# Two copies of a recurrent chunk on ScalarE, and two weight loads at another place in the queue

### What is the reference?

```python
# recurrent part: 16 heads of 64, after the projections r, k, v, the gate g and the decay d
def step(S, inp):
    r_t, k_t, v_t, d_t = inp
    kv = k_t[..., :, None] * v_t[..., None, :]
    y = jnp.einsum('bhi,bhij->bhj', r_t, S + u[None, :, :, None] * kv)
    return (d_t[..., None] * S + kv, y)
# y: normalized per head, times g, times W_o

# branch: for l in (0, 1), x is (2048, 1024)
q, k, v = split(shift_token(x) @ wqkv[l], 3)          # 1024 x 1536
q, k = rotary_xpos(l2norm(q) * qs, l2norm(k) * ksc)
x = x + local_attention(q, k, v) @ wo[l]              # 512 x 1024
h = layernorm(shift_token(x)) @ w1[l]                 # 1024 x 2*2730
x = x + (a * gelu(g)) @ w2[l]                         # 2730 x 1024
```

### What does the change do?

In `phase2` the copy to `kkt` and the cast to `Sbf` are done by ScalarE; the matmuls of y and of the update, and the first write to `stp`, wait for ScalarE's semaphore accordingly. In `phase4` the loads of layer 1's `wq_lo` and `wo` are issued in layer 0's GEGLU, after the last w1 matmuls and ahead of the first w2 load, and no longer at the start of layer 1's attention. The w2 loads no longer wait for the stores of h4.

```diff
-            p.emit("vector", lambda v: v.tensor_copy(kkt, pw0b[:, 0:1024]), waits=[(sm, None)], incs=[(sv, 1)])
-            kkt_done = sv.n
-            p.emit("vector", lambda v: v.tensor_copy(Sbf, Sst), waits=[(sv, None), (sm, None)],
-                   incs=[(sv, 1)])
+            p.emit("scalar", lambda sc: sc.activation(kkt, pw0b[:, 0:1024], AF.Copy),
+                   waits=[(sm, None)], incs=[(sa, 1)])
+            kkt_done = sa.n
+            p.emit("scalar", lambda sc: sc.activation(Sbf, Sst, AF.Copy),
+                   waits=[(sv, None), (sm, None)], incs=[(sa, 1)])
+            sbf_done = sa.n
...
-                p.emit("tensor", ymm, waits=[(sv, aev_done), (s_v[sl_], s_v[sl_].n)] +
+                p.emit("tensor", ymm, waits=[(sv, aev_done), (sa, sbf_done), (s_v[sl_], s_v[sl_].n)] +
...
-                    waits=[(sv, kkt_done)], incs=[(sm, 1)])
+                    waits=[(sa, kkt_done)], incs=[(sm, 1)])
...
-                    waits=[(sm, u_done)], incs=[(sv, 1)])
+                    waits=[(sm, u_done), (sa, sbf_done)], incs=[(sv, 1)])
...
-            if l > 0:
-                p.emit("gpsimd", lambda gp, l=l: gp.dma_start(
-                    out=self.wq_lo.rearrange("p (g n) -> p g n", g=3),
-                    in_=d["wqkv"][l].rearrange("(g p) n -> p g n", p=128)[:, 5:8, :]),
-                    waits=[(sm, None), (sv, None)], incs=[(sgw, 16)])
-                p.emit("gpsimd", lambda gp, l=l: gp.dma_start(
-                    out=wo_sb2.rearrange("p (g n) -> p g n", g=4),
-                    in_=d["wo"][l].rearrange("(g p) n -> p g n", p=128)),
-                    waits=[], incs=[(sgw, 16)])
...
             h4st_t = [sh4st[0].n, sh4st[1].n]
+            if l == 0:
+                p.emit("gpsimd", lambda gp: gp.dma_start(
+                    out=self.wq_lo.rearrange("p (g n) -> p g n", g=3),
+                    in_=d["wqkv"][1].rearrange("(g p) n -> p g n", p=128)[:, 5:8, :]),
+                    waits=[(sm, None), (sv, None)], incs=[(sgw, 16)])
+                p.emit("gpsimd", lambda gp: gp.dma_start(
+                    out=self.wo2.rearrange("p (g n) -> p g n", g=4),
+                    in_=d["wo"][1].rearrange("(g p) n -> p g n", p=128)),
+                    waits=[], incs=[(sgw, 16)])
...
-                    waits=[(sm, None), (sv, None), (sh4st[0], h4st_t[0]), (sh4st[1], h4st_t[1])],
+                    waits=[(sm, None), (sv, None)],
```

### What did one profiled run look like?

One profiled execution on the slowest core, in us unless ns is written; L12 is line 12 of the kernel. 1 busy time (PEld: TensorE's weight loads), 2 busy tenths in 40 slices (PEclk: granted clock), 3 DMA queues, 4 the chain that ended last, 5 costly groups with the idle time before them and its releaser, 6 DMA issues.

```text
span 4572.6 us, 40140 instructions; the slowest of 8 cores (4535.6 to 4572.6 us)
## 1 busy us (share of the span) xinstructions
PE 2379.6 (52%) x11904; PEld 1128.6 (25%) x11904; DVE 1895.8 (41%) x4429; ACT 857.2 (19%) x1814; POOL 66.2 (1%) x60
## 2 busy tenths in 40 slices
PE   1444555577121153454454798664454446797850
PEld 0222322333111121121111343331121112343320
DVE  4555445564577712423435321122433444321243
ACT  2232323333000011221221111001122222111010
POOL 0000000000000000000000000000000000000000
PEclk9665656678555586666556899887556557898975
DMA  5100000301311132000011221431000030223224
GB/s 123 46 11 10 10 10 19 56 28 46 79 46 46 36 93 26 0 1 0 1 26 35 42 68 56 102 69 8 0 1 0 1 51 13 52 62 77 79 76 167
DMA packets 181684, 190.83 MB, mean 42 GB/s; under 512 B 77696, under 2 KB 139520, under 8 KB 181440
## 3 DMA queue, kind: packets, MB, share of 16 engines
q1 hardware_dynamic: 139648, 131.67, 9.3%
q0 software_dynamic: 41824, 56.59, 8.1%
HBM read 184.00 MB, written 60.82 MB: 54 GB/s over the span
## 4 chain that ended last, share of the span: by engine, by line
PE 44%; DVE 26%; issue 9%; ACT 9%; DMA 8%; DVEq 1%; POOL 1%; SPq 0%; ACTq 0%; POOLq 0%
PE ps L1360 12%; PE ps L1430 7%; PE ps L1051 4%; ACT arena_b L1158 4%; PE pw L1151 4%; DVE arena_b L440 3%; PE pw L589 3%; PE ps L521 2%; DMA arena_b<-w2p 2%; DMA arena_f<-s_d 2%; PE ps L409 2%; PE pw L1222 2%; PE pw L1177 2%; DVE arena_f L784 2%; PE pw L886 1%
## 5 line engine op out<-in xcount | busy, mean ns | idle before, releaser
L1360 PE MATMUL ps<-arena_b 128*128 128x512 bf16 x2816 | 641.8, 392 | 70.3 <-DVE arena_b L1375 70.2
L1360 PEld LDWEIGHTS ps<-arena_b 128*128 128x128 bf16 x2816 | 281.6, 100 | 436.5 <-issue 126.3
L1430 PE MATMUL ps<-arena_b 128*128 128x512 bf16 x1408 | 313.4, 386 | 108.1 <-DMA arena_b<-w2p 108.1
L1163 DVE TENSOR_TENSOR arena_b<-arena_b,arena_f 128x128 bf16<-128x128 bf16 x448 | 130.5, 292 | 508.2 <-ACT arena_b L1158 507.2
L1375 DVE SCALAR_TENSOR_TENSOR arena_b<-ps,arena_f,arena_b 128x512 bf16<-128x512 f32 x176 | 131.6, 751 | 483.5 <-ACT arena_b L1370 428.3
L1151 PE MATMUL pw<-arena_b 64*128 64x128 bf16 (+1 forms) x448 | 185.5, 419 | 281.3 <-ACT arena_b L1158 279.9
L1051 PE MATMUL ps<-arena_b 128*128 128x512 bf16 x768 | 186.4, 402 | 169.7 <-DVE arena_b L1039 137.9
L1158 ACT ACTIVATE arena_b<-pw 128x128 bf16<-128x128 f32 (+1 forms) x448 | 195.3, 438 | 394.3 <-PE pw L1151 394.2
L1370 ACT ACTIVATE arena_b<-ps,arena_f 128x512 bf16<-128x512 f32 x176 | 121.0, 687 | 555.4 <-PE ps L1360 555.3
L1430 PEld LDWEIGHTS ps<-arena_b 128*128 128x128 bf16 x1408 | 139.6, 99 | 281.9 <-issue 121.8
L440 DVE SCALAR_TENSOR_TENSOR arena_b<-arena_f 128x256 bf16<-128x256 f32 x320 | 153.2, 479 | 100.0 <-ACT arena_f L435 100.0
(11 more groups left out here) (177 smaller groups left out, 3215.5 us busy)
## 6 DMA issues: line engine op xcount, KB each, us to landing
h_d<-arena_b SPq DMA_DIRECT2D x176, 128.0 KB, 1.8
arena_b<-h_d SPq DMA_DIRECT2D x16, 1408.0 KB, 6.5
arena_f<-x SPq DMA_DIRECT2D x32, 512.0 KB, 4.8
arena_b<-w1p POOLq DMA_DIRECT2D x4, 3072.0 KB, 24.1
arena_b<-w2p POOLq DMA_DIRECT2D x4, 2816.0 KB, 24.1
arena_b<-w1p POOLq DMA_DIRECT2D x4, 2560.0 KB, 28.6
arena_b<-rq_d SPq DMA_DIRECT2D x16, 512.0 KB, 5.0
s_d<-arena_f SPq DMA_DIRECT2D x16, 512.0 KB, 2.6
```

Source lines behind the costliest of these rows:

```text
L1163: p.emit("vector", lambda v, ab_=ab_, oo=oo, mko=mko, msk=msk: v.tensor_tensor(ab_[:, oo + mko: oo + mko + 128], ab_[:, oo + mko: oo + mko ...
L1360: last = t.matmul(pb.ap()[:], wb[:, k * 1536 + (2 * pi + agi) * 128: k * 1536 + (2 * pi + agi) * 128 + 128], z1[:, k * T + tt4 * 512: k * ...
L1430: last = t.matmul(pb.ap()[:], wb2[:, k * C + ctO * 128: k * C + ctO * 128 + 128], hs[:, k * 512:(k + 1) * 512], start=(k == 0), stop=(k == ...
```

### How fast was the old version?

| | |
|---|---|
| timed runs, slowest core | 4586.48 and 4765.18 us (median 4675.83) |
| the profiled execution's own time | 4574.14 us |
| its span | 4572.6 us (cores: 4535.6 to 4572.6) |
| PE (TensorE matmul) busy | 2379.6 us, 52% |
| DVE (VectorE) busy | 1895.8 us, 41% |
| ACT (ScalarE) busy | 857.2 us, 19% |
| POOL (GpSimd) busy | 66.2 us, 1% |
| granted TensorE clock, mean | 0.70 of full speed |
| chain that ended last | PE 44%, DVE 26%, issue 9%, ACT 9%, DMA 8% |

### Did it help?

The edit saved 0.59% of the run time.

The changed kernel takes 4567.86 us in the median, the kernel before 4592.25 us. Both medians take in slow executions, in which some cores ran at a lower granted clock, and every ratio here is of the others alone. The ratio is 0.9941, with a 95% interval from 0.9921 to 0.996: about 27 us less (0.0059 x 4592), between 18 and 36. It is a small gain, but clear of the noise, and lies inside 2%. The predicted 4562 us, with a range from 4540 to 4605, holds it.

The account below looks back on a forecast made before the run. VectorE was taken to set the chunk loop's pace. From the profiled 4574 us, 18 us off for chunks and 14 - 10 - 4 = 0 for loads and wait, allowing a few us for a timed run: 4562 us, range 4540 to 4605.

Parts of the forecast that it names:

- The recurrent chunks: Chunk loop of phase2: two copies leave VectorE, masking starts 1.13 us sooner per chunk, 16 chunks save 18 us.
- one reading: Chunk loop: VectorE works almost without a gap and sets the pace of 16 chunks, some 27 us each.
- The loads ahead of w2: Layer 0's GEGLU in phase4: 2176 KB queued ahead of the first w2 load cost 14 us.
- a lower price of 10 and an upper one of 22 us: Cost of 2176 KB ahead of w2: 10 us by the attention's return, up to 22 by the w2 load's rate.
- The loads gone from the attention: Start of layer 1's attention: without two loads the wait falls from 29.94 to 21.23 us, with issues about 10 us.
- The dropped wait: The w2 loads in phase4 no longer wait for the h4 stores: some 2 us back in each layer.
- The rival: Whole kernel near 4590 us: loads cost 22 us, return 8.7; late matmuls eat most of 18 us; no separate chance.

### Why was the prediction right although its terms were off?

The main cause of the gain of 27 us (18 to 36) is that two copies left VectorE, which sets the pace of the recurrent chunks: with ScalarE doing these two copies and nothing else changed, 15 chunk periods took 390.7 us instead of 405.0, as in the changed kernel: 14 of the 24 us that the stages account for. The other 10 us come from `phase4`. There the moved loads alone gave 4.7 us and the dropped wait alone 8.9, but both together only 10.4, since in layer 0 both hide the same wait for a store.

**The recurrent chunks.** The prediction was that the masking starts 1.13 us sooner in each chunk, that ScalarE's copies are never waited for, and that the 16 chunks save 18 us. The mechanism is right, though one reading was too strong: VectorE does not work almost without a gap. It was busy for 318.7 of 429.1 us of the chunks (74%), and in each chunk it waits some 4 us for TensorE, GpSimd and ScalarE in turn. The chunk is one chain, mostly of VectorE's operations, and the two copies were links of it. ScalarE's copy of the keys took 1006 ns, its cast of the state 632 ns, and both ended before they were needed: the copy 6.8 us before the masking starts, the cast 1.7 us before it ends. The Trainium skill, page "ScalarE: Activation LUTs", section "What ACT_TABLE_LOAD costs", has 186 ns plus 0.833 ns per column for such an instruction, which gives estimates of 1039 and 612 ns here; the trace agrees within 4%. The gap ahead of the masking fell from 2.30 to 1.14 us in the mean of a core, 1.15 us less. But the period fell only from 27.00 to 26.05 us, by 0.95, and the stage by 14 us. The step that failed took the shift of one instruction for the shift of the whole chunk. From the masking to the first y matmul it takes 0.12 us more (2.73 to 2.85), in the issue time behind the last masking, where a second semaphore is waited for now. Another 0.02 us lie within the 16 evictions and 0.02 between the two halves of the state update; the step from the evictions to the state update, whose first instruction has a new wait too, did not change (0.20 us). The rest of the 0.2 us is spread over the short steps of the normalization. That the new waits themselves cost this was not tested by a run; the traces show where the time lies.

**The loads ahead of w2.** The prediction was 14 us for 2176 KB put in front of a load that is waited for. Between the kernel with only the wait dropped and the changed kernel, which adds the loads (and the copies, which don't act there), the first w2 matmul of layer 0 moves from 27.4 to 41.3 us: 13.9 us, or some 15 by the six cores of the former whose granted clock was 0.70. The term was right in size, and partly by luck: the prediction had a lower price of 10 and an upper one of 22 us and took 14 between them without working it out. That the price goes by bytes fits the trace: between 2820 and 2850 us the changed kernel's DMA engines had no time left over (mean busy share 1.07, by the profile's reckoning), and before, between 2846 and 2870 us, none either (1.01).

**The loads gone from the attention.** The prediction was a return of about 10 us, from the difference between the starts of the two attentions: 29.94 us of waiting with the loads, 21.23 without. It was 14.4 us (44.8 to 30.4 from the first issue to the first matmul), and 14.7 with the loads moved alone. The step that failed took the first attention for a twin of the second without the loads. A small part is that it was read on a single core, the slowest: on that core it took 37.3 us from the first issue to the first qkv matmul, and the eight cores of the same execution lay between 30.1 and 37.3, with 33.5 in the median. But the medians give only 44.8 - 33.5 = 11.3 us, so the single core accounts for 1 of the 4 us that were missing. The other 3 are that the two starts are not alike: in the medians of all six kernels the first attention takes 32.0 to 33.5 us, and the second, freed of the loads, 30.1 to 30.6. What makes the first one slower was not looked into. So the loads cost 13.9 us at one place and gave 14.4 at the other: moved, they are nearly worthless, because at both places TensorE waits for them. With the old wait kept, the move brought 4.7 us, since it covered that wait: the loads were issued while the last h4 store was under way, and the w2 load followed them after 0.38 us.

**The dropped wait.** The prediction was 2 us in each layer, the latency of a store. Dropped alone, it gave 4.6 and 4.3 us, in the changed kernel 5.3 in layer 1. The earlier issue accounts for 1.8 us of each of the first two, and for 2.2 of the last. What the prediction didn't see is that two loads of h4, of 1408 KB each, also wait for the store, on SyncE's queue, so that the dropped wait changes which queue begins first. In the kernel before they were issued just ahead of the w2 load, here in layer 1 (timeline, then the landings of the two h4 loads by source):

```profile
4193.64 1.20 SPq L1419 DMA_DIRECT2D arena_b<-h_d  x2
4194.18 1.07 POOL L1410 DMA_DIRECT2D arena_b<-w2p  x1 [155.44 <-DMA h_d<-arena_b]
```

```profile
DMA to landing us min/median/max: 10.8/18.6/26.4
```

The first h4 load landed after 10.8 us and lay there unused until the w2 load came, after 26.0. The second h4 load, which the first w2 matmul doesn't need, landed together with the w2 load, after 26.4. In the changed kernel the w2 load goes first:

```profile
4152.79 1.05 POOL L1412 DMA_DIRECT2D arena_b<-w2p  x1 [153.53 <-DVE arena_b L1368]
4154.22 7.91 SPq L1421 DMA_DIRECT2D arena_b<-h_d  x2
```

```profile
DMA to landing us min/median/max: 21.6/23.2/24.9
```

The w2 load lands after 22.4 us, at 4175.2, and the first h4 load after 21.6, at 4175.8; neither has been early for nothing. The second h4 load, after 24.9, is now some 4 us behind them, and no matmul waits for it yet. The Trainium skill says in "DMA: Bandwidth & Descriptors", section "Queues, rings and completion order", that each DMA engine goes round between the queues that have work for it; two queues that slow each other down are what these rows show. That this order is the source of the last 3 us is read from these landings, not isolated by a run.

**The sum.** It was 18 us for the chunks and nothing for the loads; it is 14 and 10, that is 24 by the stages and 27 by the times. The term of the chunks was 4 us too large. Those of the attention and of the dropped wait were too small, by 4 us and by 6 (4.6 and 5.3 in place of 2 and 2). That the time came out so near is luck in part: the gain was 6 to 9 us larger than predicted, and the kernel before, which the prediction set at some 4580 us in timed runs (4574 and a few us), took 4592. The two errors had opposite signs. The rival, a slower kernel near 4590 us because the loads cost 22 us and the copies eat their own gain, fell: the loads cost 13.9 us and returned 14.4, and the copies are not waited for.

**What the order of the loads is worth.** With the two loads issued behind the first w2 load, the first w2 matmul came 7.9 us sooner than in the changed kernel, and the ratio to the kernel before was 0.9928 (0.9901 to 0.9954), where the changed kernel had 0.9941 (0.9921 to 0.996). The remaining 6.0 us over the kernel without loads at that place show in the h4 load, which took 28.8 us beside them and 23.0 without (medians of the cores).

### What carries over to other kernels?

Work taken off the engine that sets a loop's pace gains its own time less what the steps behind it lose: here 1.15 us moved and 0.95 gained per chunk, so price the period and not the one instruction that starts sooner. A prefetch gains little where its queue is waited for: put ahead of a load that is itself waited for, 2176 KB cost 13.9 us to save 14.4, and behind it they cost 6.0. A stage's price that is read from its twin elsewhere in the program is an estimate with an error of its own: here one core was 4 us off the median of the eight, and the twins themselves differed by some 2 to 3 us in the medians.

### What was not expected of the hardware?

A wait of 1.8 us on a store cost 4.3 to 4.6 us; the traces point to the order in which two queues begin, which it decided: the w2 load's time to landing fell from 26.0 to 22.4 us when it was issued 1.4 us ahead of the h4 loads instead of 0.5 us behind them. The price of the same 2176 KB of weights was nearly the same at two quite different places, 13.9 and 14.4 us, although at one of them the h4 loads ran beside them. And the w2 load of the second half, with one h4 load of 1408 KB issued 1.4 to 1.6 us ahead of it on SyncE's queue, took 18.35 to 19.73 us for 2816 KB on the eight cores of the changed kernel; the Trainium skill's fit in "DMA: Bandwidth & Descriptors", section "Anatomy of one DMA — SWDGE (gpsimd) path", 2 us and 436 KB per us, gives an estimate of 15.2 us for the 5.77 MB that are read for it in f32, so the measured load is slower than this estimate. The h4 load beside it and the other cores' loads at the same time may account for the difference; no run here has the load by itself.
